# Modulation and projections in one stage, GpSimd spreading the side rows, attention's first loads begun in it, exponentials two steps behind the minima

### What does this kernel compute?

```python
mod = (_silu(L0_c) @ L0_wmod).reshape(B, 6, 1, -1)
sa, ca, ga, sb, cb, gb = (mod[:, 0], mod[:, 1], mod[:, 2], mod[:, 3], mod[:, 4], mod[:, 5])
ga = (2 * (ga >= 0) - 1) * jnp.maximum(jnp.abs(ga), 0.25)      # gb likewise
h = _layernorm(x) * (1 + ca) + sa
q, k, v = h @ Wq.T, h @ Wk.T, h @ Wv.T
...
scores = einsum('bqgrd,bkgd->bgrqk', q, k) * scale + bias
attn = softmax(scores)
x = x + ga * (einsum('bgrqk,bkgd->bqgrd', attn, v) @ Wo.T)
h = _layernorm(x) * (1 + cb) + sb
x = x + gb * _L0_ffn_ref(h, ...)                                # 8 experts, top 2
```

### What was edited?

Modulation and projections become one stage, with its loops written out. Only the first two rows (shift and scale) are formed at its start, from the first 2 MB of the matrix; they are turned into columns, and ScalarE applies them when it copies the transposed tile, in four operations of 128x128 in place of one of 128x512. VectorE normalises a tile in one operation. The other four rows are formed after the first group of four tiles; GpSimd's queue writes them out and reads them back spread. SyncE's queue begins attention's constants and its first keys and queries within the stage, once the first batch's projections are in DRAM. In attention the exponentials follow the minima by two steps.

```diff
-SA, CA, GA, SB, CB, GB = range(6)
+SA, CA = range(2)
+GA, SB, CB, GB = range(4)
...
+    def whiten(self, nc, out, src, j):
+        return nc.vector.tensor_scalar(out, src, self.mean[:, j, 0:1], self.rstd[:, j:j + 1], ALU.subtract, ALU.mult)
...
-def modulation(nc, c_t, wmod, mod_dram, rows_bc, fetch, rest_in):
-def projections(nc, x, xt, x_in, wq, wk, wv, idn, q_scale, weights_in, rest_in, rows_bc, v_all, q_dram, k_dram):
+def project_inputs(nc, x, c_t, wmod, mod_dram, wq_t, wk_t, wv_t, ident, q_scales, rows_bc, v_all, q_dram, k_dram,
+                   prefetch):
...
+    RX, RH, RT, RO, RS = 8, 4, 2, 4, 2
+    LOADS = NT // SUP
+    ITEMS = G + 2
+    PAIRS = G + 1
+    SIDE = 4
...
+                def load(k):
+                    if k >= RX:
+                        sp.wait_ge(h_done, k - RX + 1)
+                    sp.dma_start(xt[:, k % RX, :], x[k * P:(k + 1) * P, :]).then_inc(x_in[k % RX], 16)
+                sp.dma_start(ct[:], c_t.rearrange("(k p) b -> p k b", p=P)).then_inc(c_in, 16)
+                for k in range(SUP):
+                    load(k)
+                sp.dma_start(idn[:], ident).then_inc(idn_in, 16)
+                for k in range(C):
+                    sp.dma_start(wm[:, k, 0:2 * DM], wmod[k * P:(k + 1) * P, 0:2 * DM]).then_inc(w_in[k], 16)
+                sp.dma_start(q_scale[:], q_scales).then_inc(weights_in, 16)
+                for weight, src in ((wq, wq_t), (wk, wk_t), (wv, wv_t)):
+                    sp.dma_start(weight[:], src.rearrange("(k p) n -> p k n", p=P)).then_inc(weights_in, 16)
+                for k in range(SUP, RX):
+                    load(k)
+                for k in range(C):
+                    sp.dma_start(wm[:, k, 2 * DM:], wmod[k * P:(k + 1) * P, 2 * DM:]).then_inc(rest_w_in[k], 16)
+                for k in range(RX, NT):
+                    load(k)
+                    if k == NT - SUP:
+                        for slot in range(RS):
+                            sp.wait_ge(stage_out[slot], LOADS // B * PAIRS // RS * 32)
+                        prefetch(sp)
...
+            @block.gpsimd
+            def _(pool):
+                pool.wait_ge(rows_done, SIDE)
+                for v in range(SIDE):
+                    pool.dma_start(mod_dram[v], row[32 * v:32 * v + B, v, :]).then_inc(mod_out, 16)
+                pool.wait_ge(mod_out, SIDE * 16)
+                for v in range(SIDE):
+                    for b in range(B):
+                        pool.dma_start(rows_bc[:, b, v, :], mod_dram[v, b, :].partition_broadcast(P)).then_inc(rest_in, 16)
+                pool.wait_ge(rest_in, SIDE * B * 16)
...
+                def statistics(s):
                     for j in range(SUP):
-                        l = u * SUP + j
-                        dve.wait_ge(x_in[l % RX], (n + 1) * 16)
-                        ln.statistics(nc, xt[:, l % RX, :], j)
-                    ln.deviation(nc, dve, n * 2 + u)
-                def split(n, u, item):
-                    slot = (u * PAIRS + item) % RS
-                    bank = (u * ITEMS + item) % RO
-                    dve.wait_ge(hi_done, n * (2 * PAIRS) + u * PAIRS + item + 1)
+                        k = s * SUP + j
+                        dve.wait_ge(x_in[k % RX], (k // RX + 1) * 16)
+                        ln.statistics(nc, xt[:, k % RX, :], j)
+                    ln.deviation(nc, dve, s)
+                def norm(k):
+                    if k >= RH:
+                        dve.wait_ge(tp_done, k - RH + 1)
+                    ln.whiten(nc, hn[:, k % RH, :], xt[:, k % RX, :], k % SUP).then_inc(h_done, 1)
+                def columns():
+                    for v in range(2):
+                        dve.wait_ge(first_done, v + 1)
+                        nc.vector.tensor_copy(first[0:B, v, :], pm[v][0:B, :]).then_inc(first_copied, 1)
+                    dve.wait_ge(turned, 1)
+                    for v in range(2):
+                        src = pm[0][:, v * C * B:(v + 1) * C * B].rearrange("p (c b) -> p c b", b=B)
+                        nc.vector.tensor_scalar(cols[:, v, :, :], src, float(v), None, ALU.add).then_inc(cols_done, 1)
+                def other_rows():
+                    dve.wait_ge(side_done, 1)
...
+                statistics(0)
                 for j in range(SUP):
-                    norm(0, j)
-                with dve.Fori(0, NT // BODY - 1) as n:
-                    body(n, True)
-                body(NT // BODY - 1, False)
+                    norm(j)
+                columns()
+                for s in range(LOADS):
+                    if s + 1 < LOADS:
+                        statistics(s + 1)
+                    for item in range(PAIRS):
+                        if s + 1 < LOADS and item < SUP:
+                            norm((s + 1) * SUP + item)
+                        split(s, item)
+                    if s == 0:
+                        other_rows()
...
-                    nc.scalar.activation(ht[:, u, :, j * P:(j + 1) * P], tp[l % RT][:], ACT.Copy).then_inc(ht_done, 1)
...
+                def transposed(k):
+                    s, j = divmod(k, SUP)
+                    b = k // NB
+                    act.wait_ge(tp_done, k + 1)
+                    if j == 0 and s >= 2:
+                        act.wait_ge(out_done, (s - 1) * ITEMS)
+                    for c in range(C):
+                        last = nc.scalar.activation(ht[:, s % 2, c, j * P:(j + 1) * P], tp[k % RT][:, c, :], ACT.Identity,
+                                                    scale=cols[:, CA, c, b:b + 1], bias=cols[:, SA, c, b:b + 1])
+                    last.then_inc(ht_done, 1)
...
+                act.wait_ge(weights_in, 4 * 16)
+                act.wait_ge(cols_done, 2)
+                for j in range(SUP):
+                    transposed(j)
+                for s in range(LOADS):
+                    if s + 1 < LOADS:
+                        ln.root(nc, act, s + 1)
+                    for item in range(PAIRS):
+                        high(s, item)
+                        if s + 1 < LOADS and item < SUP:
+                            transposed((s + 1) * SUP + item)
+                    values(s)
...
+                def first_rows():
+                    pe.wait_ge(silu_step, 2)
+                    for k in range(C):
+                        pe.wait_ge(w_in[k], 16)
+                        for v in range(2):
+                            last = nc.tensor.matmul(pm[v][0:B, :], act_c[:, k, :], wm[:, k, v * DM:(v + 1) * DM],
+                                                    start=(k == 0), stop=(k == C - 1))
+                            if k == C - 1:
+                                last.then_inc(first_done, 1)
+                    pe.wait_ge(first_copied, 2)
+                    for v in range(2):
+                        for c in range(C):
+                            last = nc.tensor.transpose(pm[0][:, (v * C + c) * B:(v * C + c + 1) * B],
+                                                       first[0:B, v, c * P:(c + 1) * P], idn[0:B, 0:B])
+                    last.then_inc(turned, 1)
+                def side_rows():
+                    for k in range(C):
+                        pe.wait_ge(rest_w_in[k], 16)
+                        for v in range(SIDE):
+                            q = 32 * v
+                            last = nc.tensor.matmul(pm[1][q:q + B, :], act_c[:, k, :], wm[:, k, (2 + v) * DM:(3 + v) * DM],
+                                                    start=(k == 0), stop=(k == C - 1), tile_position=(0, q))
+                    last.then_inc(side_done, 1)
...
+                pe.wait_ge(idn_in, 16)
+                for k in range(RT):
+                    transposes(k)
+                first_rows()
+                for k in range(RT, SUP):
+                    transposes(k)
+                pe.wait_ge(weights_in, 4 * 16)
+                for s in range(LOADS):
+                    pe.wait_ge(ht_done, (s + 1) * SUP)
+                    for item in range(ITEMS):
+                        project(s, item)
+                        if s + 1 < LOADS and item < SUP:
+                            transposes((s + 1) * SUP + item)
+                    if s == 0:
+                        side_rows()
...
+class Keys:
...
+    def load_keys(self, sp, k_dram, u):
+        b, g = divmod(u, G)
+        for s in range(4):
+            sp.dma_start(self.kp[s * D:(s + 1) * D, u % 2, :].bitcast(F32),
+                         k_dram[b, s % 2, g * D:(g + 1) * D, :]).then_inc(self.k_in[u % 2], 16)
+    def load_queries(self, sp, q_dram, load):
+        u, l = divmod(load, PAIRS_U // 2)
+        for s in range(4):
+            for k, first in enumerate((NB - (l + 1) * 2, l * 2)):
+                sp.dma_start(self.qp[s * D:(s + 1) * D, load % 2, :, k, :].bitcast(F32),
+                             q_dram[u, s // 2, :, first * P:(first + 2) * P]
+                             .rearrange("(r d) t -> d r t", d=D)).then_inc(self.q_in[load % 2], 16)
...
```

(214 more changed lines are left out.)

94 lines of the change are left out of this document (24 added, 70 removed).

### What did one profiled run look like?

One profiled execution on the slowest core, in us unless ns is written; L12 is line 12 of the kernel. 1 busy time (PEld: TensorE's weight loads), 2 busy tenths in 40 slices (PEclk: granted clock), 3 DMA queues, 4 the chain that ended last, 5 costly groups with the idle time before them and its releaser, 6 DMA issues. The chain is left out here.

```text
span 2137.4 us, 49163 instructions
## 1 busy us (share of the span) xinstructions
PE 1909.9 (89%) x17520; PEld 1369.9 (64%) x17521; DVE 1519.8 (71%) x3313; ACT 1215.9 (57%) x2287; POOL 300.0 (14%) x340
## 2 busy tenths in 40 slices
PE   3999699999999999999999999959994499999996
PEld 0555378778777787787777877745553355555553
DVE  3555278888888888888888888856775566666665
ACT  1222288888888888888888888840111522222221
POOL 0000000000000000000000000000000145554543
PEclk7999799999999999999999999989995599999998
DMA  7453512121121121211211211125676345555554
GB/s 267 144 163 124 141 26 68 29 68 30 46 50 47 29 69 29 51 46 44 53 47 30 58 39 31 27 71 188 215 233 220 82 73 97 90 93 91 95 91 60
DMA packets 119230, 184.64 MB, mean 86 GB/s; under 512 B 19468, under 2 KB 70668, under 8 KB 116248
## 3 DMA queue, kind: packets, MB, share of 16 engines
q1 hardware_dynamic: 78072, 97.48, 16.4%
q0 software_dynamic: 20224, 46.74, 11.7%
q10 hardware_dynamic: 20736, 37.76, 5.0%
HBM read 116.63 MB, written 65.30 MB: 85 GB/s over the span
## 5 line engine op out<-in xcount | busy, mean ns | idle before, releaser
L669 ACT ACTIVATE a_xs<-a_xs,a_mn 128x1664 f32<-128x1664 f32 (+15 forms) x512 | 614.4, 1202 | 96.9 <-DVE a_mn L620 95.4
L746 PE MATMUL a_t<-a_idn,a_xs 128*128 128x128 f32 x4352 | 633.0, 277 | 14.4 <-ACT a_rt L691 9.9
L620 DVE CUSTOM_DVE_ANT_0 a_xs<-a_s,a_dist 128x1024 f32<-128x1024 f32 (+7 forms) x512 | 503.7, 988 | 188.4 <-PE a_s L721 185.3
L746 PEld LDWEIGHTS a_t<-a_idn,a_xs 128*128 128x128 f32 x4352 | 497.1, 141 | 126.8 <-issue 32.3
L721 PE MATMUL a_s<-a_kp,a_qp 128*128 128x512 f32 (+3 forms) x1280 | 449.0, 416 | 51.5 <-DVE a_mn L620 32.7
L685 ACT ACTIVATE a_pt<-a_t 128x512 f32<-128x512 f32 x704 | 397.6, 588 | 80.8 <-PE a_t L746 80.0
L630 DVE COPY a_pt<-a_t 128x512 f32<-128x512 f32 x384 | 264.1, 688 | 43.1 <-PE a_t L746 42.8
L758 PE MATMUL a_o<-a_pt,v_all 128*32 128x128 f32 x8704 | 290.7, 275 | 0.0
L721 PEld LDWEIGHTS a_s<-a_kp,a_qp 128*128 128x128 f32 x1280 | 205.4, 193 | 78.7 <-DVE a_mn L620 59.3
L758 PEld LDWEIGHTS a_o<-a_pt,v_all 128*32 128x32 f32 x8704 | 221.9, 109 | 48.9 <-issue 37.1
L586 POOL COPY a_recw<-a_rec 128x256 f32<-128x256 f32 x64 | 25.6, 401 | 1312.0 <-DVE a_rec L636 1312.0
(11 more groups left out here) (142 smaller groups left out, 1555.8 us busy)
## 6 DMA issues: line engine op xcount, KB each, us to landing
a_qp<-q_dram SPq DMA_DIRECT2D x256, 128.0 KB, 3.2
p_xt<-x SPq DMA_DIRECT2D x32, 256.0 KB, 3.2
q_dram<-p_hi ACTq DMA_DIRECT2D x32, 256.0 KB, 2.5
q_dram<-p_lo ACTq DMA_DIRECT2D x32, 256.0 KB, 2.8
a_kp<-k_dram SPq DMA_DIRECT2D x32, 256.0 KB, 5.6
o_dram<-a_os POOLq DMA_DIRECT2D x128, 64.0 KB, 1.8
g_ot<-o_dram SPq DMA_DIRECT2D x32, 256.0 KB, 3.9
g_xt<-x SPq DMA_DIRECT2D x32, 256.0 KB, 2.8
```

Of the source, the lines that this page charges most:

```text
L620: nc.vector.tensor_tensor_reduce(out=xs[:, n % XR, r, row:row + b - a], in0=sp_ps[hs % 2][:, 0:b - a], in1=dst[:, off + a:off + b], scale= ...
L669: nc.scalar.activation(xs[:, n % XR, r, a:b], xs[:, n % XR, r, a:b], ACT.Exp, scale=-1.0, bias=mn[:, n % XR, r, 1 + small:2 + small], accu ...
L746: last = nc.tensor.transpose(bank(n, b)[:, r * P:(r + 1) * P], xs[:, n % XR, r, b * P:(b + 1) * P], idn[:])
```

### How long did it take before?

| | |
|---|---|
| median of three runs | 2140.16 us |
| profiled execution, its own time | 2139.16 us |
| its span in the trace | 2137.4 us |
| TensorE busy | 1909.9 us (89%) |
| VectorE busy | 1519.8 us (71%) |
| ScalarE busy | 1215.9 us (57%) |
| 120 to 200 us (projections): TensorE / VectorE / ScalarE busy | 77.31 / 46.82 / 21.70 us |
| 500 to 1000 us (attention): TensorE / VectorE / ScalarE busy | 475.51 / 412.51 / 432.89 us |
| granted TensorE clock, 0 to 42 / 120 to 200 / 250 to 290 us | 0.81 / 1.00 / 0.68 |

### What happened to the run time?

Run time went down by 2.4%.

The changed kernel takes 2088.14 us (median of four runs, 2087.57 to 2092.72) against 2139.41 us before (median of four): a ratio of 0.9763, 95% interval 0.9746 to 0.978, so 51 us less. Its profiled execution has a span of 2085.7 us.

The account below looks back on a forecast made before the run. Bounds: the chain to the first projection, TensorE within the projections, and the wait for loads ahead of attention's first scores. Terms: 23 - 9 + 14 + 2 + 5 = 35 us off, giving 2105 us, between 2088 and 2120 us.

Parts of the forecast that it names:

- the term for the exponentials' distance: In attention: a later exponential frees ScalarE's copies, for which TensorE's weight loads wait 23.1 us; 5 us off.
- The start, 23 us off: Start to first projection matmul, at 51.48 us before: two rows and four tiles ready by 28 us, 23 us off.
- The projections' stretch, 9 us back: Within the stage: side rows cost TensorE 4 us and a loss of about 8 us, normalising returns 3; net 9 back.
- Normalising was put at 3 us: Within the projections: normalising a tile in one operation instead of two may return 3 us.
- The wait for attention's first loads, 14 us off: Between projections' last copy and attention's first scores: early loads cut 17 us to about 3 us, 14 us off.
- The clock ahead of attention, 2 us: Ahead of attention's first scores: perhaps 2 us more off, from a clock with less idle time to fall in.
- later exponentials would make TensorE wait for them: In attention: 1 us at each of 64 pairs, nothing from copies, ending at 2174 us; slower by over 0.2% given 0.03.

### Why was the prediction right in direction and range, and too small by a third?

The forecast was 2105 us, 35 us off, with 2088 as the lower bound; 51 us came off, 2088.14 us, at the very edge. That the range held, by 0.14 us, was luck: the term for the exponentials' distance was 20 us too small, and that for the projections 7 us too favourable, which hid part of it. With the projections as forecast the kernel would have ended near 2081 us, outside the range. Term by term:

- **The start, 23 us off: right.** Fewer rows and no trip through DRAM put the first projection matmul at 27.97 us in place of 51.48 us, 23.5 us less.
- **The projections' stretch, 9 us back: too small, 16.0 us.** The part that was foreseen was there: 3.6 us of matmuls for the four side rows, and 8.2 us in which TensorE waits because VectorE's ten operations on them stand ahead of the next group's statistics. Behind that wait came 2.4 us of slow clock, which the forecast had not counted. With the side rows moved behind the seventh group this stall was gone and the kernel took 2082.66 us. Normalising was put at 3 us and gave more: groups that nothing disturbed followed each other at 22.5 us in place of 23.5 us, and TensorE's six short waits for normalised tiles, 4.2 us in all, were gone (that the single operation did this is argued, not tested alone). What was left out is a collision: attention's early loads run beside the projections' stores, which took 6.8 and 8.5 us to land instead of 2.5 and 3.9 us without these loads; ScalarE waited for its staging buffer, VectorE for ScalarE, and TensorE for VectorE's next tile. With those loads moved back to attention's start this stretch was 8.6 us shorter.
- **The wait for attention's first loads, 14 us off: right.** It fell from 17.9 to 2.4 us. Net of the collision the early loads are worth some 6 us; without them the kernel took 2096.22 us, 8.1 us more, 3.0 us of it in later stages whose code is the same.
- **The clock ahead of attention, 2 us: did not come.** Over attention's first 14 us it was granted 0.50 before and 0.51 after, over the next 15 us 0.81 and 0.78. The shorter wait did not keep it up.
- **Exponentials two steps behind the minima in place of one, 5 us: the term that failed, 25.5 us.** This is half of the measured gain and the main cause of it. With one step put back alone, the kernel took 2114.67 us and attention 1164.4 us; with two steps as the only change to the kernel before, that took 2112.02 us and attention 1138.0 us.

The last 3.8 us that came off lie in stages whose code is the same; the forecast had no term for them, and no cause is claimed.

The mechanism of the term that failed had been named: exponentials that wait for minima hold back the copies that free PSUM banks, and TensorE waits for the banks. The size was taken from a single row, the 23.1 us for which weight loads waited for one kind of copy, and only a part of it was counted. The same view had the others. Over 290 to 1400 us TensorE's matmuls alone waited 9.9 us for the copies of the reciprocals, and 9.7 and 1.9 us for ordinary copies. Those 21.5 us fell to 1.5 us. TensorE was busy 95% of attention (855.43 of 900 us), so its waits for ScalarE could be expected to cost nearly their full length. The sum of all its rows that name ScalarE, 21.5 us over 1110 of 1164 us, was the estimate to make: it comes to 22 or 23 us, against 25.5 us measured.

Where the exponential hurts: the copy of the reciprocals alone, moved ahead of it, brought the kernel to 2131.0 us from 2140.03 us and attention down by 5.5 us of the 25.5 us. By TensorE's waits that were left (8.4 us and 4.1 us over 900 us, all for ordinary copies), the remainder lies at many places, and a greater distance reaches them all.

The forecast feared that later exponentials would make TensorE wait for them. With two steps, and with three (2079.32 us), the only such wait is one of 0.6 us at attention's start, which the kernel before has too. The third step still took 8 us off attention; after two, TensorE's matmuls waited only 1.5 us for ScalarE, but its weight loads did so longer: 44.6, 15.1 and 9.4 us per 900 us with one, two and three steps. The Trainium skill, "Perfetto Trace Analysis", section "Identifying the Most-Contended Engine", says that the matmuls' busy share is a poor measure of what is left and that of the weight loads a good one. The runs agree. These are the windows of 400 to 1300 us (length, then busy us of PE, PEld, DVE, ACT, POOL with counts, clock, DMA share, GB/s) of before, of after and of three steps:

```profile
400.00:1300.00 900.00, 855.43 (x11288) 704.15 (x11281) 741.17 (x1598) 779.05 (x1400) 73.35 (x150) 1.00 0.18 45
```

```profile
400.00:1300.00 900.00, 873.10 (x11576) 723.77 (x11577) 757.18 (x1639) 798.58 (x1435) 75.04 (x154) 1.00 0.19 47
```

```profile
400.00:1300.00 900.00, 875.46 (x11684) 729.88 (x11682) 762.55 (x1654) 811.69 (x1449) 74.86 (x153) 1.00 0.19 47
```

From two steps to three the matmuls' busy time rises by 0.3%, that of the weight loads by 0.8% and the number of instructions by 0.9%; attention's time fell by 0.7%.

### What carries over to other kernels?

Where an engine that works in program order serves two consumers, put the work whose input comes late a few steps further behind, so that its wait and its length do not stand ahead of copies that free buffers of the busiest engine; here the third step still gained, and no step made TensorE wait longer for the late work. To size such a change, add up all the waits of the busiest engine that name the engine to be relieved, not one row, and do it twice. TensorE's matmul rows alone gave some 22 us where 25.5 us came and under 2 us where 8.1 us came; its weight loads' rows alone, scaled to the length of attention, gave some 39 us and 7 us. Neither is the gain; together they bracketed the large one, and the weight loads' rows alone pointed at the small one. A load that is begun early is paid for where it runs: look whose stores share the DMA engines in that stretch, and how many staging buffers stand between them and the next write.

### What did the runs show that was not expected?

- A gap of 2.4 us ahead of attention's first scores left TensorE's clock as low afterwards as one of 17.9 us: 0.51 and 0.50 over the first 14 us, after 1.00 ahead of either gap. TensorE was busy 10.6 and 10.4 us of these 14 us; what kept the clock low was not tested. A gap of 8.2 us within the projections was followed by eight matmuls in 5.53 us in place of 3.60 us (granted clock 0.50 over the first 4 us), and one of 4.95 us by eight in 4.91 us (0.50 over 3 us).
- ScalarE's four copies of 128x128 with a scale and a shift took 1.51 us together where one copy of 128x512 took 0.60 us. In the projections, where TensorE sets the pace, that cost nothing that could be seen: undisturbed groups took 22.5 us, 1 us less than before.
- Moving the side rows behind the seventh of eight groups took away a stall of some 10.6 us, but some 1.5 us came back in a larger stall beside the early loads, and 3.3 us in the wait ahead of attention: the 2 MB that spread the side rows now run beside the last stores, whose low parts landed in 5.5 us in place of 2.8 us.
